# Attention with a convolution behind it: a fourth score bank and two more GpSimd adds in every fourth slot, later maxima and later shift copies in the others

**Profiler page.** How to read it: one execution, slowest core, us unless ns; L and a number is a source line. 1 busy time by engine, 2 the same in 40 slices (tenths; PEclk the granted TensorE clock), 3 DMA queues, 4 the chain that set the end, 5 groups by cost and what they waited for, 6 DMA issues and landing times.

```text
span 2595.4 us, 38904 instructions
## 1 busy us (share of the span) xinstructions
PE 2456.9 (95%) x13768; PEld 917.5 (35%) x13768; DVE 1927.7 (74%) x2645; ACT 1144.3 (44%) x2059; POOL 1103.1 (43%) x970
## 2 busy tenths in 40 slices
PE   6899999999999999999999999988999999999999
PEld 2223333333333333333333333332344444444444
DVE  5777787768778777778777898976766967967515
ACT  4455555555555645555555555556332132132100
POOL 1366466556546746655664664555103012021000
PEclk9999999999999999999999999999999999999999
DMA  4213132131322213222221331322433734633534
GB/s 126 64 58 85 52 108 76 43 104 39 89 90 69 83 33 104 76 69 85 62 85 54 109 88 59 84 76 85 171 130 134 271 131 162 232 141 130 195 105 171
DMA packets 162783, 267.95 MB, mean 103 GB/s; under 512 B 80160, under 2 KB 80288, under 8 KB 162592
## 3 DMA queue, kind: packets, MB, share of 16 engines
q1 hardware_dynamic: 162320, 264.41, 31.5%
q10 hardware_dynamic: 272, 1.05, 0.1%
HBM read 195.54 MB, written 52.69 MB: 96 GB/s over the span
## 4 chain that ended last, share of the span: by engine, by line
PE 78%; DVE 12%; issue 4%; DMA 2%; ACT 2%; POOL 1%; SPq 1%; DVEq 0%; ACTq 0%; POOLq 0%
PE bank L833 29%; PE bank L740 14%; PE bank L714 12%; PE bank L665 11%; PE bank L675 7%; DVE nmax L1265 6%; PE bank L686 4%; DVE prob_sum L1258 3%; ACT prob L915 1%; DMA q_top<-shift 1%; DVE val L1277 1%; PE bank L696 1%; DVE bn L212 1%; PE bank L727 1%; DVE den_sb L1286 0%
## 5 line engine op out<-in xcount | busy, mean ns | idle before, releaser
L1265 DVE TENSOR_REDUCE nmax<-bank 128x1 f32<-128x512 f32 x1024 | 651.5, 681 | 242.4 <-PE bank L686 230.3
L915 ACT ACTIVATE prob<-bank 128x512 f32<-128x512 f32 x1024 | 561.0, 593 | 534.0 <-PE bank L714 533.7
L833 PE MATMUL bank<-v,u_slab 128*128 128x512 f16 x3456 | 746.9, 379 | 0.0
L1095 POOL TENSOR_TENSOR prob_sum<-prob_sum,prob 128x512 f32<-128x512 f32 x354 | 482.8, 1364 | 381.7 <-ACT prob L915 380.8
L740 PE MATMUL bank<-prob,val 128*64 128x512 f32 x2048 | 499.3, 608 | 0.0
L833 PEld LDWEIGHTS bank<-v,u_slab 128*128 128x128 f16 x3456 | 338.1, 98 | 407.0 <-issue 0.8
L1258 DVE TENSOR_TENSOR prob_sum<-prob_sum,prob 128x512 f32<-128x512 f32 x354 | 341.6, 965 | 7.4 <-DVE val L1277 0.2
L686 PE MATMUL bank<-k_hi,q_hi 64*128 64x512 f16 x1024 | 200.6, 385 | 49.0 <-DVE nmax L1265 47.5
L714 PE MATMUL bank<-q_hi,k_hi 64*128 64x512 f16 x1024 | 197.1, 380 | 44.3 <-ACT prob L915 43.7
L740 PEld LDWEIGHTS bank<-prob,val 128*64 128x64 f32 x2048 | 124.7, 136 | 239.4 <-issue 205.5
L714 PE MATMUL bank<-q_lo,k_hi 64*128 64x512 f16 x1024 | 196.1, 377 | 11.2 <-DMA q_top<-shift 11.1
(11 more groups left out here) (145 smaller groups left out, 2838.8 us busy)
## 6 DMA issues: line engine op xcount, KB each, us to landing
u_slab<-u_scratch SPq DMA_DIRECT2D x72, 1024.0 KB, 5.0
xs<-x SPq DMA_DIRECT2D x28, 1024.0 KB, 6.0
tile<-x_scratch SPq DMA_DIRECT2D x26, 1024.0 KB, 6.6
u_scratch<-u_w SPq DMA_DIRECT2D x96, 192.0 KB, 2.8
den_sb<-recip_scratch SPq DMA_DIRECT2D x128, 128.0 KB, 2.9
x_scratch<-xr SPq DMA_DIRECT2D x16, 1024.0 KB, 4.3
xr<-x SPq DMA_DIRECT2D x15, 1024.0 KB, 7.6
res<-x_scratch SPq DMA_DIRECT2D x14, 1024.0 KB, 8.2
```

The source lines that it names most:

```text
L833: mm = pe.matmul(bank_at(pos, co)[:].rearrange("p (i n) -> p i n", i=2), slab[:, l, c, co * P:(co + 1) * P], image[v][:, 2 * c:2 * c + 2, ...
L915: act.activation(prob[:, (2 * u + e) % 8], sc_bank[bank_turn(s * 16 + 2 * u + e, 16 * HPI)[0]][:], ACT.Exp, scale=float(D) ** -0.5).then_i ...
L1095: nc.gpsimd.tensor_tensor(acc, in0, prob[:, (2 * kc + 1) % 8], ALU.add).then_inc(s1["sum1"], 1)
L1265: dve.tensor_reduce(nmax[:, seg, part:part + 1], src[:], AX.X, ALU.max, negate=True)\
```

**Old kernel.**

| | before |
|---|---|
| time, median of 3 | 2588.8 us (2584.37 to 2589.14) |
| the profiled execution | 2597.18 us, span 2595.4 us |
| TensorE (PE) busy | 2456.9 us, 95% |
| VectorE (DVE) busy | 1927.7 us, 74% |
| ScalarE (ACT) busy | 1144.3 us, 44% |
| GpSimd (POOL) busy | 1103.1 us, 43% |
| chain that ended last, by engine | PE 78%, DVE 12%, issue 4%, DMA 2%, ACT 2% |

**Task.**

```python
def _L0_conv_ref(x, Wq, bq, Wk, bk, Wv, bv):
    t = x.reshape(B, C, S).transpose(0, 2, 1)
    q = (t @ Wq.T + bq).reshape(B * NUM_HEADS, S, hd)
    k = (t @ Wk.T + bk).reshape(B * NUM_HEADS, S, hd)
    v = (t @ Wv.T + bv).reshape(B * NUM_HEADS, S, hd)
    scores = jnp.einsum('gqd,gkd->gqk', q, k) / jnp.sqrt(hd)
    attn = jax.nn.softmax(scores, axis=-1)
    wv = jnp.einsum('gqk,gkd->gqd', attn, v)
...
x = x + _L0_conv_ref(_gn(x), ...)
x = x + _L1_conv_ref(_gn(x), ...)
```

**Change tried.** Score tiles of short slots (14 of 16: those ahead of the last five slots) rotate through four banks, the fourth being `qk_bank`; TensorE takes the least recently used. In the same 14 slots the even adds of units 2 and 5 are GpSimd's. In long slots the eight pairs of maxima stand at units 0, 1, 2, 3, 4, 4, 5, 6 in place of 0, 1, 2, 2, 3, 4, 4, 5. ScalarE's four copies of the shifts follow both exps of unit 6 in long slots and stay between the two in short ones.

```diff
-MAX_AT = {(0, "a"): 0, (1, "a"): 1, (2, "a"): 2, (2, "c"): 3, (3, "a"): 4, (4, "a"): 5, (4, "c"): 6, (5, "a"): 7}
+MAX_AT = ({(0, "a"): 0, (1, "a"): 1, (2, "a"): 2, (2, "c"): 3, (3, "a"): 4, (4, "a"): 5, (4, "c"): 6, (5, "a"): 7},
+          {(0, "a"): 0, (1, "a"): 1, (2, "a"): 2, (3, "a"): 3, (4, "a"): 4, (4, "c"): 5, (5, "a"): 6, (6, "a"): 7})
+EVEN_BY_POOL = (2, 5)
+DIRECT = HPH + 1
...
+def score_banks():
+
+    turn, ago, seen = [], [], {b: b - 4 for b in range(4)}
+    for n in range(16 * B * HPI):
+        h = n // 16
+        short = h % HPH == HPH - 1 and h < B * HPI - DIRECT
+        b = min(range(4 if short else 3), key=lambda k: seen[k])
+        turn.append(b)
+        ago.append(n - seen[b])
+        seen[b] = n
+    return turn, ago
...
@@ project_qk
+                    if which == 0 and j == 0:
+                        pe.wait_ge(s1["exp_done"], 4 + 16 * HPH * (t - 1))
...
@@ scores
                 for e in range(2):
-                    b, ago = bank_turn(s * 16 + u * 2 + e, 16 * HPI)
+                    n = 16 * h + 2 * u + e
                     if part == 0:
-                        pe.wait_ge(s1["exp_done"], 16 * h + 2 * u + e + 5 - ago)
+                        pe.wait_ge(s1["exp_done"], 4 + n + 1 - score_ago[n])
+                        if score_turn[n] == 3:
+                            pe.wait_ge(s1["qk_out"], 1 + 8 * (h // HPH + 2))
...
@@ slot of ScalarE
                     exp_tile(h, s, u, 0, added)
-                    if nxt and u == UNITS - 2:
+                    late = r < 3 and (s < HPH or more)
+                    if nxt and u == UNITS - 2 and not late:
                         gather_shift(h + 1)
                     exp_tile(h, s, u, 1, added)
+                    if nxt and u == UNITS - 2 and late:
+                        gather_shift(h + 1)
...
@@ GpSimd
+            def add_even(h, s, kc):
+                pool.wait_ge(s1["exp_done"], 4 + 16 * h + 2 * kc + 1)
+                acc = psum_acc[:, s % 2, 0]
+                pool.wait_ge(s1["sum0"], 7 + 7 * h + kc - 1)
+                nc.gpsimd.tensor_tensor(acc, acc, prob[:, (2 * kc) % 8], ALU.add).then_inc(s1["sum0"], 1)
...
                     if u >= 2 and not den_direct(s, more):
+                        if s % HPH == 3 and u - 1 in EVEN_BY_POOL:
+                            add_even(h, s, u - 1)
                         add_tile(h, s, u - 1)
...
@@ slot of VectorE
-                        if place == "d" and u >= 2 and not den_direct(s, more):
+                        if place == "d" and u >= 2 and not den_direct(s, more) and not (r == 3 and u - 1 in EVEN_BY_POOL):
                             add_tile(h, s, u - 1)
```

More of the change, by code:

```diff
@@ L88, in bank_turn, with ring_items @@
     return bank_of(n), next(d for d in range(1, period) if bank_of(n - d) == bank_of(n))
-def ring_items(u, nxt, prev, v_units, stat):
-    at = {place: [("max", MAX_AT[u, place])] if nxt and (u, place) in MAX_AT else [] for place in "ac"}
+def score_banks():
[8 more added lines that the diff above has]
+    return turn, ago
+def ring_items(u, nxt, prev, v_units, stat, proj):
+    at = {place: [("max", MAX_AT[proj][u, place])] if nxt and (u, place) in MAX_AT[proj] else [] for place in "ac"}
     at["d"] = [("value", u // 2)] if v_units and u % 2 else []
@@ L108, in stat_units @@
     return (2, 4) if s == 2 else ()
-DIRECT = HPH + 1
 def den_direct(s, more):
@@ L189, in build @@
         qk_bank = bank[7]
+        score_bank = sc_bank + [qk_bank]
+        score_turn, score_ago = score_banks()
         s_const = sem("const_loaded")
@@ L703, in scores @@
                 for e in range(2):
-                    b, ago = bank_turn(s * 16 + u * 2 + e, 16 * HPI)
+                    n = 16 * h + 2 * u + e
                     if part == 0:
-                        pe.wait_ge(s1["exp_done"], 16 * h + 2 * u + e + 5 - ago)
+                        pe.wait_ge(s1["exp_done"], 4 + n + 1 - score_ago[n])
+                        if score_turn[n] == 3:
+                            pe.wait_ge(s1["qk_out"], 1 + 8 * (h // HPH + 2))
                 for n in (2 * part, 2 * part + 1):
                     for e in range(2):
-                        b, _ = bank_turn(s * 16 + u * 2 + e, 16 * HPI)
+                        dst = score_bank[score_turn[16 * h + 2 * u + e]]
                         rows = slice(e * D, (e + 1) * D)
@@ L713, in scores @@
                         q_op = (q_hi, q_hi, q_lo, q_top)[n][half][rows, :, tok]
-                        mm = pe.matmul(sc_bank[b][:].rearrange("p (j t) -> p j t", t=TOK), k_op, q_op,
+                        mm = pe.matmul(dst[:].rearrange("p (j t) -> p j t", t=TOK), k_op, q_op,
                                        start=(n == 0), stop=(n == 3))
@@ L757, in slot @@
                     items = ring_items(u, nxt, "direct" if den_direct(s - 1, more) else prev, proj and r == 2,
-                                       stat_units(s, more))
+                                       stat_units(s, more), proj)
                     def run(place):
@@ L914, in exp_tile @@
                     act.wait_ge(s1[f"sum{e}"], 7 * h + (u + 4 if u < 4 else 7 + max(u - 4, 1)))
-                act.activation(prob[:, (2 * u + e) % 8], sc_bank[bank_turn(s * 16 + 2 * u + e, 16 * HPI)[0]][:], ACT.Exp,
+                act.activation(prob[:, (2 * u + e) % 8], score_bank[score_turn[16 * h + 2 * u + e]][:], ACT.Exp,
                                scale=float(D) ** -0.5).then_inc(s1["exp_done"], 1)
```

**Forecast.** TensorE was taken to bound the attention, but not alone, waiting for VectorE's maxima and ScalarE's exps. Terms of 20 + 8 + 3 - 6 gave 25 us of gain, so 2564 us, between 2546 and 2584 us.

**Outcome.** Faster: a run takes 1.5% less time than it did.

The changed kernel takes 2547.0 us (median of four runs, 2545.5 to 2553.39) against 2587.5 us before on the same chip: a ratio of 0.985, 95% interval 0.983 to 0.9869, 40.5 us less. The forecast was 2564 us with a range down to 2546, so the result lies 1 us inside its lower end.

A forecast was written before the change was run, and what follows sets the result against it.

The forecast's parts named there:

- Short slots give 1.4 us each, 20 us in all: In 14 short slots an even add and two exps leave the chain, 2.1 us a slot, less 0.7 us for DMAs.
- The shift's DMA takes back 0.7 us in the first unit behind a short slot: The product reading the shift stands near 847 us, not 848.6, as its DMAs take 1.33 us to issue: 0.7 us off.
- One ring wait of about 0.53 us goes in each of 15 long slots with value projections: 8 us: In 15 long slots with value projections, unit 2's second maximum moves to unit 3, removing one of two ring waits: 8 us.
- 0.1 us of switching in each of 30 other long slots: 3 us: In the 30 long slots without value projections, moving the maximum saves some 0.1 us of switching each, 3 us.
- Late shifts cost 6 us: Last maxima one unit later and copies about 0.5 us later make some shifts arrive late: 6 us charged.
- The way to the slower side, late shifts and GpSimd holding VectorE's adds: Shift 1 us late in most of 45 long slots, VectorE's adds held in short ones: 45 us cost, 2603 us; slower 0.10.

**Why the prediction was right on the side and low on the size.**

The kernel became 40.5 us faster (2587.5 to 2547.0 us, ratio 0.985, interval 0.983 to 0.9869); the forecast was 25 us faster, 2564 us. The measured time lies 1 us inside the range of 2546 to 2584 us. The main cause is the fourth score bank in the 14 short slots: taken out of the changed kernel it costs 20 us (2567.0 us), and on the kernel before it gives 19 us (2589.9 to 2570.7 us), about 3 of which belong to the new order of banks, which no longer begins anew with each image. The later maxima of long slots are next, 16 us when undone (2563.2 us), then the two even adds given to GpSimd, 8 us when undone (2555.4 us). The later copies, the fourth part, lose 9.5 us: with them between the exps again the kernel takes 2537.5 us. These four add up to 35 us, but they count one loss twice. Only where maxima and copies are both late is the short slot 7 longer by 1.1 us, 8 us in all, so undoing either gives these back. Counted once, and with the new order of banks, the parts come to 46 us; the 5 us above the measured 40.5 us are within what the scatter of the runs leaves open.

- *Short slots give 1.4 us each, 20 us in all.* Measured 1.32 and 1.46 us, 19 us. The size is right by luck, as errors cancel. The add taken off VectorE was put at 0.6 us and measures 0.61 us a slot. Of the bank I wrote that the last exps of units 5 and 7 would both leave the chain, since a tile would wait for the exp four back. (Mostly it is the first exp of the unit: the second tile of unit 6 waits for the tile three back, the first of unit 5, and the wait ends with one exp of 0.59 us.) Unit 5's left it, and with it a wait in unit 4 of 0.38 us that I had not counted because VectorE's waits hid it. Unit 7's did not: TensorE still waits 0.56 us there. The tiles behind a short slot go by three banks, and as the fourth was used by tile 12 of 16, their turn is three back. Behind slot 7 it waited 1.05 us before, as the old order of banks began anew with each image and went two tiles back, so 0.49 us were won there by the new order and not by the bank. Against all this stands what the later maxima and copies cost the short slots, 0.36 us in slot 3 and 1.1 us in slot 7, which I had not charged there. Writing out the old and the new order of banks would have shown both steps back, three and two.
- *The shift's DMA takes back 0.7 us in the first unit behind a short slot.* The direction is borne out: with the fourth bank taken by tiles 3, 7, 11 and 15 of a short slot in place of 0, 4, 8 and 12, 7.5 us of waits for exps turned into 7.9 us of waits for the shift's transfer between 500 and 1700 us, and the kernel took 2551.7 us, no faster than the changed one. In the changed kernel itself this limit lies behind the wait for the exp and costs little: all its waits for the transfer in that stretch are 1.7 us.
- *One ring wait of about 0.53 us goes in each of 15 long slots with value projections: 8 us.* The mechanism and the size hold: one of the two waits of 0.53 us is gone, and the slots are 0.66 and 0.60 us shorter, 9 us. The length is no proof of the size by itself, as smaller waits of 0.17 us and, in slot 6, of 0.22 us for VectorE have come, and the pair of maxima left the costly place of the next step.
- *0.1 us of switching in each of 30 other long slots: 3 us.* This term was mis-sized the most, and I had no row for it: 0.37 us, 11 us. A pair of maxima between the scores and the sums of unit 2 costs 0.58 us (0.89 against 0.31 us) and 0.22 us at the head of a unit. The trace of before shows no wait there, and I took the place for nearly free; the distances of the starts would have told. In slot 1 of the first seven images a wait of 0.43 us or more for maxima went as well, 3 us, which I had not counted.
- *Late shifts cost 6 us.* This step failed. TensorE's waits for the shift in 500 to 1700 us are 4.5 us before and 1.7 us after, and over the whole attention 11.1 and 8.5 us. The copies start when the transpose is done, 6.6 us ahead of the end of slot 6 whether they stand between the exps or behind them. There was a cost of the later copies, and a larger one, 9.5 us, but by another way: the second exp of unit 6 comes earlier, GpSimd's add starts earlier and runs into VectorE's adds, VectorE enters short slot 7 late by 1.2 us, and TensorE waits 1.11 us for maxima there. With the copies back the slot is 1.14 us shorter, seven times 8 us.
- *The way to the slower side, late shifts and GpSimd holding VectorE's adds.* The second half exists (mean VectorE add 965 ns before, 1117 ns after), but costs about 10 us, not 45, and it arises in the long slot ahead of a short one, not in the short one. It takes both the later maxima and the later copies: with the maxima early again and the copies late, the short slot 7 also takes 18.77 us.

Of the contention the Trainium skill, "SBUF — State Buffer", section "SBUF: two separate sides", says that a VectorE operation with two SBUF inputs and a GpSimd operation that reads SBUF contend for a common pair of ports by an exclusive lock, which whichever starts first holds for the whole instruction. The traces here agree: VectorE's two adds took 3.43 us beside GpSimd's and 1.48 us mostly without them, and in the slow case VectorE's subtraction and its second add each end 0.55 us behind the end of the GpSimd instruction beside them, a little less than the 0.66 us that one of them takes alone.

What is left open is a remainder of about 5 us between the parts and the whole, and the waits for the shift's transfer behind second slots of images, up to 2.9 us before and up to 1.7 us after. In one trace of each kernel they stand behind two to four of the eight such slots where the maxima are early and behind three to seven where they are late, but come to no more in sum (3.1 to 6.9 us against 2.9 to 5.1 us). So the shift may well come late more often, as the prediction feared; that it costs more is not shown.

**What to carry to other kernels.**

When one of two regions has an extra buffer, write out how far back each use reaches in both, the first uses behind the region above all: the phase in which the extra buffer leaves decides what they wait for. When one generated order replaces another, compare both at every boundary, also where no new buffer is used. Before a wait is counted as a gain, look which wait stands right behind it; here an exp hid a transfer, and VectorE's waits hid an exp. An engine that finishes its part earlier is not a gain by itself: ask what it lets start, and beside what that will then run.

**What the runs showed of the hardware that was not expected.**

- Moving four copies of 0.23 us each on ScalarE changed the time of three VectorE instructions from 2.1 to 4.9 us, through GpSimd's start. GpSimd's own instructions went from 1.27 to 1.72 us at the same place.
- Two 64-row products take 0.22 us among their like, and 0.58 us of TensorE's time where they stand between the last scores and the 128-row sums of a unit, with no wait that the profile names.
- Lengths of long slots of one kind repeat to about 0.01 us from image to image and from kernel to kernel (28.87 or 28.50 us), all but the second slots and the last image, so that a table of them separates parts that the scatter of the whole, 2 to 13 us, can't.
